# State-space and attention kernel: where the zero column of the shifted layout is read from, and where the final norm is computed

### What does this kernel compute?

```python
def _L0_attn_ref(x, W1, b1, W2, b2, conv_w, conv_b, ...):
    gate = sigmoid(x @ W2 + b2)
    u = sigmoid(_causal_depthwise_conv(x @ W1 + b1, conv_w, conv_b))
    y = _selective_scan(u, ...)          # 16 states a channel
    return y * gate @ Wo + bo

def shift_token(t):                      # second half of the features comes from the token before
    t1, t2 = jnp.split(t, 2, axis=-1)
    t2 = jnp.pad(t2, ((0, 0), (1, 0), (0, 0)))[:, :-1]
    return jnp.concatenate([t1, t2], axis=-1)

def _layer(x, ...):
    x = x + attention(shift_token(x)) @ wo
    h = layernorm(shift_token(x)) * lg + lb
    a, g = jnp.split(h @ w1 + b1, 2, axis=-1)
    return x + a * gelu(g) @ w2 + b2

x = _layernorm(x + _L0_attn_ref(x, ...))
x = _layernorm(x + _L0_ffn_ref(x, ...))  # two layers
```

### What was edited?

First, the zero column: `tensor_copy` within SBUF becomes a multiplication by zero of two columns of a PSUM tile that the next instruction reads anyhow.

Second, `last_norm` is gone from all engines. In the second FFN, GpSimd adds the saved input to the attention's output in `x0T`; VectorE adds FFN output and bias to that in one instruction (`final_x`); TensorE transposes the pair to rows of tokens one step later (`turn`); VectorE sums and centres them (`row_means`); ScalarE squares them with a sum, four activations a pair (`row_squares`). The inverse deviations are made in two lots (`row_scales`: pairs 0 to 6, then pair 7), since they need another table than the gelu; the rows are then scaled in place, even pairs by GpSimd and odd ones by VectorE, and stored. The loops over pairs 2 to 7 of this FFN are unrolled.

```diff
             def normal(n):
                 ...
-                nc.vector.tensor_copy(second_half(n, 3)[:, :, 0:1], second_half(n, 0)[:, :, 0:1])
+                nc.vector.tensor_scalar(second_half(n, 3)[:, :, 0:1], seqs(pW[:, 1, :])[64:128, :, 0:1], 0.0, None, ALU.mult)

 # TensorE
+                def turn(n):
+                    pe.wait_ge(Q["x_updated"], Q0["x_updated"] + n + 1)
+                    if n == 0:
+                        pe.wait_ge(LNS["log_variance"], PAIRS * DEPTH)
+                    else:
+                        pe.wait_ge(rows_centred, n)
+                    for b in range(XB):
+                        mm = nc.tensor.transpose(pR[:, b, :], fin[n % 2][:, 128 * b:128 * b + 128], ident[:])
+                    mm.then_inc(fin_turned, 1)
...
+                    for i in range(1, PAIRS):
+                        step(i)
+                        turn(i - 1)
+                    down(PAIRS - 1, NC - 1)
+                    turn(PAIRS - 1)

 # ScalarE
+                def row_squares(n):
+                    act.wait_ge(rows_centred, n + 1)
+                    if n > 0:
+                        act.wait_ge(dev_squared, n)
+                    for b in range(XB):
+                        mm = nc.scalar.activation(dev[:, b, :], rows[:, n, b, :], ACT.Square, accum_out=dev_sum[:, n, b:b + 1])
+                    mm.then_inc(dev_squared, 1)
+
+                def row_scales(k, a, b):
+                    act.wait_ge(dev_squared, b)
+                    nc.scalar.activation(row_rstd[:, a:b], dev_sum[:, a:b], ACT.Ln, scale=1.0 / D, bias=eps[:]).then_inc(row_logs, 1)
+                    act.wait_ge(row_logs, k + 1)
+                    nc.scalar.activation(row_rstd[:, a:b], row_rstd[:, a:b], ACT.Exp, scale=-0.5).then_inc(rstd_rows, 1)
...
+                    for i in range(2, PAIRS):
+                        step(i, False)
+                        if i < PAIRS - 1:
+                            row_squares(i - 2)
+                    nc.scalar.preload_act_table_set("natural_log_exp_and_others")
+                    row_squares(PAIRS - 3)
+                    row_squares(PAIRS - 2)
+                    row_scales(0, 0, PAIRS - 1)
+                    row_squares(PAIRS - 1)
+                    row_scales(1, PAIRS - 1, PAIRS)

 # VectorE
+                def final_x(n):
+                    dve.wait_ge(Q["down_chunk"], Q0["down_chunk"] + NC * (n + 1))
+                    dve.wait_ge(x_summed, n + 1)
+                    if n >= 2:
+                        dve.wait_ge(fin_turned, n - 1)
+                    nc.vector.scalar_tensor_tensor(out=seqs(fin[n % 2][:]), in0=seqs(pO[:]), scalar=f["b2"][:, 0:1],
+                                                   in1=x0T[:, 2 * n:2 * n + 2, :], op0=ALU.add, op1=ALU.add
+                                                   ).then_inc(Q["x_updated"], 1)
+
+                def row_means(n):
+                    dve.wait_ge(fin_turned, n + 1)
+                    nc.vector.tensor_reduce(row_sum[:], pR[:], AX.X, ALU.add).then_inc(rows_summed, 1)
+                    dve.wait_ge(rows_summed, n + 1)
+                    nc.vector.tensor_scalar(less_row[:], row_sum[:], -1.0 / D, None, ALU.mult).then_inc(mean_ready, 1)
+                    dve.wait_ge(mean_ready, n + 1)
+                    nc.vector.tensor_tensor(rows[:, n], pR[:], less_row[:].unsqueeze(2).to_broadcast([128, XB, D]), ALU.add
+                                            ).then_inc(rows_centred, 1)
+
+                def row_norm(n):
+                    dve.wait_ge(rstd_rows, n // (PAIRS - 1) + 1)
+                    nc.vector.tensor_tensor(rows[:, n], rows[:, n], row_rstd[:, n].unsqueeze(2).to_broadcast([128, XB, D]), ALU.mult
+                                            ).then_inc(odd_rows, 1)
+
+                def step(i):
                     gated(i, 0)
-                    if not first:
+                    if l < DEPTH - 1:
                         add_x(i - 1)
+                    else:
+                        final_x(i - 1)
                     gated(i, 1)
+                    if l == DEPTH - 1 and i > 1:
+                        row_means(i - 2)
                     gated(i, 2)
...
+                    for i in range(3, PAIRS):
+                        step(i)
+                    row_means(PAIRS - 2)
+                    final_x(PAIRS - 1)
+                    row_norm(1)
+                    row_means(PAIRS - 1)
+                    for n in range(3, PAIRS, 2):
+                        row_norm(n)

 # GpSimd, after its attention
+            pool.wait_ge(ATT["p_normalised"], TILES * DEPTH)
+            for n in range(PAIRS):
+                pool.wait_ge(ATT["x_updated"], PAIRS * DEPTH - PAIRS + n + 1)
...
+                pair = x0T[:, 2 * n:2 * n + 2, :]
+                nc.gpsimd.tensor_tensor(pair[0:64], first_half(n), pair[0:64], ALU.add).then_inc(x_half, 1)
+                pool.wait_ge(x_half, n + 1)
+                nc.gpsimd.tensor_tensor(pair[64:128], second_half(n), pair[64:128], ALU.add).then_inc(x_summed, 1)
...
+            pool.wait_ge(rstd_rows, 1)
+            for n in range(0, PAIRS, 2):
+                nc.gpsimd.tensor_tensor(rows[:, n], rows[:, n], row_rstd[:, n].unsqueeze(2).to_broadcast([128, XB, D]), ALU.mult
+                                        ).then_inc(even_rows, 1)

 # SyncE
+            for n in range(PAIRS):
+                sp.wait_ge((even_rows, odd_rows)[n % 2], n // 2 + 1)
+                sp.dma_start(o_pairs[n], rows[:, n]).then_inc(stored, 16)
+            sp.wait_ge(stored, 16 * PAIRS)
```

More of the change, by code:

```diff
@@ L189, in build @@
         hid = fsb("hid", [128, NC, T])
[L190 to L195, removed]
+        fin = [fsb(f"fin{k}", [128, T]) for k in range(2)]
+        rows = fsb("rows", [128, PAIRS, XB, D])
+        row_sum = fsb("row_sum", [128, XB])
+        less_row = fsb("less_row", [128, XB])
+        dev = fsb("dev", [128, XB, D])
+        dev_sum = fsb("dev_sum", [128, PAIRS, XB])
+        row_rstd = fsb("row_rstd", [128, PAIRS, XB])
         lscope.close()
@@ L213, in pU @@
             return pGU[0:w, (0, 2, 1)[c], 1, :]
-        fps(s1, "of_pV", [128, T])
+        pR = fps(s1, "pR", [128, XB, D])
         pO = fps(s1, "pO", [128, T])
[L217 to L220, removed]
         s1.close()
@@ L233, in build @@
         LN_PER_STAGE = {n: PAIRS for n in "mean centred squared variance log_variance rstd normalised".split()}
-        LN_PER_STAGE |= {"input": 0, "turned": 0, "rows_copied": 0}
         vm_built = [sem(f"vm_built{k}") for k in range(2)]
@@ L240, in build @@
         LNS = {n: sem("ln_" + n) for n in LN_PER_STAGE}
+        x_half = sem("x_half")
+        x_summed = sem("x_summed")
+        fin_turned = sem("fin_turned")
+        rows_summed = sem("rows_summed")
+        mean_ready = sem("mean_ready")
+        rows_centred = sem("rows_centred")
+        dev_squared = sem("dev_squared")
+        row_logs = sem("row_logs")
+        rstd_rows = sem("rstd_rows")
+        even_rows = sem("even_rows")
+        odd_rows = sem("odd_rows")
         FF = {n: sem("ff_" + n) for n in FF_PER_LAYER}
@@ L277, in build @@
         sq = sem("sq")
-        stored = [sem(f"stored{q}") for q in range(2)]
+        stored = sem("stored")
         taps_ready = sem("taps_ready")
@@ L443, in _ @@
                         two_blocks(l, t + 3)
-            L, L0 = LNS, counted(LN_PER_STAGE, DEPTH)
             o_pairs = out.rearrange("(i s) (b p) d -> i p (s b) d", s=2, p=128)
[L447 to L455, removed]
+            for n in range(PAIRS):
+                sp.wait_ge((even_rows, odd_rows)[n % 2], n // 2 + 1)
+                sp.dma_start(o_pairs[n], rows[:, n]).then_inc(stored, 16)
+            sp.wait_ge(stored, 16 * PAIRS)
         @block.tensor
@@ L868, in step @@
                     down(i, 1)
+                def turn(n):
[7 more added lines that the diff above has]
+                    mm.then_inc(fin_turned, 1)
                 down(0, 0)
                 down(0, 1)
[L872 to L875, removed]
+                if l < DEPTH - 1:
+                    step(1)
+                    with pe.Fori(2, PAIRS) as i:
+                        step(i)
[4 more added lines that the diff above has]
+                        turn(i - 1)
+                    down(PAIRS - 1, NC - 1)
+                    turn(PAIRS - 1)
             for l in range(DEPTH):
@@ L879, in _ @@
                 feed(l)
-                pe.wait_ge(FF["x_updated"], PAIRS * (l + 1))
-            last_norm(DEPTH)
+                if l < DEPTH - 1:
+                    pe.wait_ge(FF["x_updated"], PAIRS * (l + 1))
         @block.scalar
@@ L1144, in attention @@
                 stretches(act, step, 1)
[L1146 to L1188, removed]
             def feed(l):
@@ L1211, in feed @@
                 nc.scalar.preload_act_table_set("gelu_and_others")
-                with act.Fori(2, PAIRS) as i:
-                    step(i, False)
+                if l < DEPTH - 1:
```

(78 more changed lines are left out.)

### What does the profiler show before the change?

One profiled execution on the slowest core, in us unless ns is written; L12 is line 12 of the kernel. 1 busy time (PEld: TensorE's weight loads), 2 busy tenths in 40 slices (PEclk: granted clock), 3 DMA queues, 4 the chain that ended last, 5 costly groups with the idle time before them and its releaser, 6 DMA issues. The chain is left out here.

```text
span 1318.1 us, 23652 instructions
## 1 busy us (share of the span) xinstructions
PE 1186.2 (90%) x8036; PEld 642.7 (49%) x8122; DVE 1088.7 (83%) x1201; ACT 898.1 (68%) x2178; POOL 714.5 (54%) x399
## 2 busy tenths in 40 slices
PE   5899898989898888599999998897899999998996
PEld 2444444444444443256666666432566666665332
DVE  3899999999999997599999997245899999983455
ACT  2877576767676673288888898432688898986325
POOL 1687777778786875266666555000666556651000
PEclk8899898999998999799999999899999999999999
DMA  6330303122121200411000000000111000000002
GB/s 181 119 126 12 137 9 128 48 89 79 58 81 48 96 32 0 84 28 26 23 24 16 24 21 18 8 0 2 25 26 25 24 22 24 24 17 2 0 0 64
DMA packets 41721, 58.26 MB, mean 44 GB/s; under 512 B 7386, under 2 KB 28612, under 8 KB 41668
## 3 DMA queue, kind: packets, MB, share of 16 engines
q1 hardware_dynamic: 41668, 57.57, 14.5%
HBM read 40.51 MB, written 2.36 MB: 33 GB/s over the span
## 5 line engine op out<-in xcount | busy, mean ns | idle before, releaser
L1593 POOL TENSOR_TENSOR hb<-hb,csb 128x1024 f32<-128x1024 f32 x128 | 300.8, 2358 | 109.8 <-DVE hb L1249 109.7
L1249 DVE TENSOR_TENSOR_SCAN hb<-dA,pB 128x1024 f32<-128x1024 f32 x128 | 291.4, 2284 | 10.5 <-PE pB L532 4.8
L551 PE MATMUL pY<-hb,ident 128*128 128x512 f32 x512 | 243.3, 598 | 0.6 <-POOL hb L1593 0.6
L1637 POOL TENSOR_TENSOR P<-P,rs 128x1024 f32<-128x1024 f32 x64 | 121.4, 1897 | 216.8 <-DVE rs L1413 216.8
L1624 POOL TENSOR_TENSOR qk<-t 128x1024 f32<-128x1024 f32 x64 | 155.0, 2423 | 127.2 <-DVE t L1372 127.2
L1105 ACT ACTIVATE P<-P,rn 128x128 f32<-128x128 f32 x512 | 198.2, 395 | 2.6 <-DVE P L1405 2.6
L953 ACT ACTIVATE dA<-delta,nA 128x510 f32<-128x510 f32 x256 | 165.2, 709 | 11.8 <-DVE hb L1249 7.5
L685 PE MATMUL pA<-wqkv,hT 128*128 128x512 f32 x256 | 129.4, 630 | 25.6 <-ACT qk_sq L1065 18.9
L551 PEld LDWEIGHTS pY<-hb,ident 128*128 128x128 f32 x512 | 96.4, 194 | 95.8 <-issue 86.4
L1240 DVE TENSOR_TENSOR pB<-du,pB 128x1024 f32<-128x1024 f32 x96 | 116.6, 1214 | 15.2 <-PE pB L535 11.3
L1105 ACT ACTIVATION_READ_ACCUMULATOR P<-P,rn 128x1 f32 x512 | 99.4, 194 | 0.0
(11 more groups left out here) (166 smaller groups left out, 2483.2 us busy)
## 6 DMA issues: line engine op xcount, KB each, us to landing
csb<-c_rows SPq DMA_DIRECT2D x64, 512.0 KB, 4.4
Vm<-V SPq DMA_DIRECT2D x64, 128.0 KB, 2.3
hT<-xT SPq DMA_DIRECT2D x64, 64.0 KB, 1.8
xin<-in_L_attn_x SPq DMA_DIRECT2D x8, 256.0 KB, 2.9
x0T<-xT SPq DMA_DIRECT2D x2, 1024.0 KB, 11.5
out<-fout SPq DMA_DIRECT2D x8, 256.0 KB, 2.3
wqkv<-in_L_ffn_wqkv SPq DMA_DIRECT2D x2, 768.0 KB
w1f<-in_L_ffn_w SPq DMA_DIRECT2D x2, 341.0 KB
```

Of the source, the lines that this page charges most:

```text
L551: mm = nc.tensor.matmul(pY[:, q // NG, :], ident[:], hb[HB[q]][:, k, :], start=False, stop=(q % NG == NG - 1 and k == 1), skip_group_check ...
L1249: nc.vector.tensor_tensor_scan(hb[HB[q]][:].rearrange("p k t -> p (k t)"), dA[q % NDA][:].rearrange("p k s t -> p (k s t)"), pB[:, q % 2]. ...
L1593: nc.gpsimd.tensor_tensor(hb[HB[q]][:], hb[HB[q]][:], csb[:, q % NG], ALU.mult).then_inc(hc_done, 1)
L1637: nc.gpsimd.tensor_tensor(P[j][:], P[j][:], rs[j % 2][:].unsqueeze(2).to_broadcast([128, HEADS, 128]), ALU.mult).then_inc(A["p_normalised" ...
```

### How long did it take before?

| what | value |
|---|---|
| profiled execution, its own time | 1320.02 us |
| its span | 1318.1 us |
| mean granted TensorE clock | 0.966 |
| TensorE, VectorE, ScalarE, GpSimd busy | 1186.2, 1088.7, 898.1, 714.5 us |
| L1264, VectorE copy of the zero column, 8 times: min, median, max | 166, 5727, 5731 ns |
| L1593, GpSimd product with C, 128x1024, mean | 2358 ns |
| L1586, GpSimd 128x512 product, mean | 1272 ns |
| L1105, ScalarE 128x128 with a sum, and the read of the sum, means | 395 and 194 ns |
| L1401, VectorE reduction 128x1024, mean | 1215 ns |
| one pair of the first stage in the loop, from copy to copy | 62.2 to 62.9 us |
| one pair of the second FFN | 8.03 us |

### Faster or slower?

| | before | after |
|---|---|---|
| median | 1320.55 us (1317.85 to 1320.77, 4 runs) | 1253.53 us (1251.52 to 1255.58, 4 runs) |
| profiled span | 1318.1 us | 1253.8 us |
| mean granted TensorE clock | 0.966 | 0.976 |
| TensorE, VectorE busy | 1186.2, 1088.7 us | 1158.0, 1043.1 us |
| zero-column instruction, min, median, max | 166, 5727, 5731 ns | 165, 166, 168 ns |

The range before was wider than the 62.2 to 62.9 us of the table on the kernel before, which came from three of its pairs.

The account below looks back on a forecast made before the run. The prediction took TensorE to bound each first-stage pair at 57.1 us plus small waits, say 57.4, with VectorE needing 53.3. Its terms: 1320.4 - 29 (loop) - 18.6 (tail) + 4 (FFN) = 1277 us, range 1263 to 1293.

Parts of the forecast that it names:

- The copy's stall: First stage's loop: the zero-column copy holds VectorE 5.73 us until GpSimd's products end; read from PSUM, about 0.2 us.
- TensorE bounds the pair at its 57.1: First stage's loop: TensorE's busy time plus small waits makes a pair 57.4 us, saving 4.8 a pair, 29 in six.
- The tail: From the last gelu's start to the end: the final norm's chain falls from 39.4 to 20.8 us, 18.6 less.
- The small negation of the row sums: Tail, in row_means: SBUF to SBUF, it waits for GpSimd's four products until 13.3 us, so centring ends at 14.1.
- gets no turn while GpSimd has work: First stage's loop: a copy within SBUF waits for GpSimd; it ended 0.04 us after GpSimd's two products.
- A pair's squares: Tail, on ScalarE: squaring a pair takes four times 0.59 us.
- The cost inside the FFN: Second FFN: six transpositions of about 0.7 us and 1 us of waiting, less 1.4 for one addition saved; plus 4.
- ScalarE's squares: Second FFN: ScalarE's squaring of rows just fits in its gaps.
- The sum: Whole kernel: 1320.4 less 29 for the loop, less 18.6 for the tail, plus 4 in the FFN, gives 1277 us.

### Why the prediction had the direction but too little of the gain

The prediction was 1277 us with a range of 1263 to 1293; 1253.5 us lies below it. The larger part of the measured gain of 67 us is the zero column: read from PSUM in place of SBUF, it alone made the kernel 42.0 us faster, and the new norm alone made it 22.4 us faster.

- **The copy's stall was read rightly.** The prediction took the 5.73 us of a copy of 128 elements for time lost to GpSimd, and 0.2 us for the form that reads PSUM, because the products next to it, which read PSUM, take 0.7 us beside a working GpSimd. In the loop of the kernel before, GpSimd was idle beside these products; the one place where it worked, behind the loop, bears the reading out (product at 514.65 for 0.68 us, GpSimd from 514.52 to 516.87). The zero column takes 0.17 us now. With the same multiplication reading SBUF instead, it was 5.73 us again and the kernel took 1292.8 us; with GpSimd's two products behind it cut to 8 tokens, the SBUF copy took 1.12 us. The Trainium skill, SBUF — State Buffer, in "Who interferes with whom", names copy and tensor_scalar with SBUF operands as operations that can take a port pair which VectorE shares with GpSimd, and says that one with at most one SBUF input outside those modes does not contend; the 0.17 and 5.73 us agree as to which form waits.
- **What failed: "TensorE bounds the pair at its 57.1".** TensorE does bound the pair, but 57.1 us was its busy time in the old profile, at the clock that it had there. The pair was to take 57.4 us, giving 4.8 us a pair and 29 us in six. It took 55.4 us in place of 62.4: 7.0 us a pair, and 41.9 up to the last zero column. The busy 57.1 us held matmuls at half clock. Behind 4.9 us of idle time TensorE had a granted clock of 0.50 (1.2 GHz) for its first 3.9 us of work, and the gate projection's instructions had a median of 1057 ns in place of 591. Without the stall TensorE is busy in 276.7 of 277.1 us, the clock stays at 1.00, and a pair's matmuls take 55.3 us, where five pairs before had a mean of 57.3. With extra matmuls that filled the idle time, the copy still stalled for 5.74 us, but a pair fell from 62.4 to 60.1 us and the kernel by 13.4 us. So seven is 2.3 of clock, by that run, and 4.7 for the rest of the stall. The sign was in the row that the prediction used: it had 0.95 for the clock. The Trainium skill, TensorE: Matmul & The Clock Gate, in Part 1, puts it as "the default state is throttled, and activity releases the throttle", which fits these rows.
- **The tail was mis-sized by 4.3 us.** It was to take 20.8 us after the last gelu and took 16.5. The small negation of the row sums, SBUF to SBUF on VectorE, was expected to wait until GpSimd had ended all its four products (13.3 us after the gelu's start), as the copy did in the loop; that it might not wait was given as one reason for the range. It took 0.29 us where 0.17 is usual, and ended (at 1244.61) with the first of the four (1244.58). So "gets no turn while GpSimd has work" was too strong a rule to draw from one place. Pair 7 was centred 8.1 us after the gelu's start, not 14.1; its last product then came behind two others on VectorE and ended after 11.8 us, not 17.9. A pair's squares were also put at four times 0.59 us, activation plus read of its sum; in the trace the reads run beside the next activation, and a pair takes about 1.3 us. Against this the stores were done 4.8 us behind the last product (1249.02), not 2.9: the last store was issued 0.7 us behind it and its issue took 0.9 us, where they had been 0.2 and 0.4 in the kernel before. Why the other 0.8 us came is open.
- **The cost inside the FFN was mis-sized too.** A net 4 us were set down: 4.2 for six times four transpositions on TensorE and 1 for a wait, less 1.4 for one addition in place of two. All between the zero column and the last gelu grew by 0.4 us; a pair of the second FFN went from 8.03 to 8.17 us. Four transpositions take about 0.44 us of TensorE's time until the next matmul can start (in the loop of pairs they start at 1222.44 and the matmul behind them at 1222.88), not 0.7, and as a pair grew by 0.14 us only, one addition in place of two gives back about 0.3 us of them. Beyond the pairs' own time, TensorE waited 1.15 us once for the logarithm of the last inner norm, as forecast, and a single wait of 1.63 us for the old second addition (ahead of the matmul at 1236.45 before) is gone. ScalarE's squares fitted into its idle time, as forecast, and so did VectorE's row sums: TensorE was busy in all of the 8.17 us.
- **The sum.** Spans give 12.9 us more in the first stage than forecast, 4.3 in the tail and 3.6 in between: 20.8 us, which brings 1277 to 1256. The rest, under 3 us, is within what runs of one kernel differ by.

What stays open is the rule by which the two engines take turns. In the loop the SBUF copy waits for three GpSimd instructions in a row; with two of them short, for one; and the negation in the tail for the rest of one. Behind the loop of the kernel before, a copy that began at 514.47, 0.05 us ahead of a GpSimd product, took 0.17 us.

### What carries over to other kernels?

Look through the trace for tiny VectorE instructions with long records: one of 128 elements cost 7 us of every pair here, and reading its operand from PSUM removed it. When a wait of TensorE is to be removed, look at the granted clock behind the wait and take the busy time at full clock, not as the profile has it: here 4.9 us of idle time were followed by 3.9 us of work at half clock, so the stall cost more than its length. The steps of a norm that fitted into the other engines' idle time, in a stage that TensorE bounds, cost nearly nothing there (0.4 us), and what stays in the tail is its last pair, the scaling of the rows and the stores.

### What did the runs show of the hardware?

- A VectorE copy or multiplication of 64 x 2 elements from SBUF to SBUF took 5.73 us beside back-to-back GpSimd work, and ended within 0.04 us of it, and 1.12 us where that work was cut short; with a PSUM input it took 0.17 us beside the same work.
- The granted clock of TensorE was down to 0.50 behind 4.9 us of idle time and was so for the first 3.9 us of work (213.11 to about 217), in the pair shown. Sixty extra matmul instructions, which kept the clock at 1.00, made the kernel 13.4 us faster, although their output is never used.
- Where both engines multiply rows that lie in SBUF (the tail), VectorE's 128x512 product took up to 1.52 us (median 1.20) in place of 0.69, and GpSimd's 1.48 us in place of the 1.03 us of the one beside which VectorE read PSUM: there each was slowed, and neither was held for all of the other's work.
